# Router logits from high and low fp16 parts, computed beside the first shared-expert tiles

**Profiler page.** How to read it: one execution, slowest core, us unless ns; L and a number is a source line. 1 busy time by engine, 2 the same in 40 slices (tenths; PEclk the granted TensorE clock), 3 DMA queues, 4 the chain that set the end, 5 groups by cost and what they waited for, 6 DMA issues and landing times.

```text
span 1813.0 us, 45039 instructions
## 1 busy us (share of the span) xinstructions
PE 1663.3 (92%) x16182; PEld 1372.7 (76%) x16183; DVE 1314.6 (73%) x2636; ACT 831.7 (46%) x1634; POOL 711.8 (39%) x622
## 2 busy tenths in 40 slices
PE   3468888999999999979998999999999999999997
PEld 2446555676676676659997888899999999999886
DVE  2559878889989989868768877655555555555686
ACT  2135445455555555535553566444444444444442
POOL 1176576667767767633203675000000000000476
PEclk9779988999999999969999999999999999999998
DMA  7041201000000000022351676211111111111466
GB/s 215 26 129 35 85 25 44 21 38 20 19 20 19 19 38 19 19 98 91 114 181 65 210 266 205 71 47 52 46 46 46 52 46 48 50 46 46 140 199 177
DMA packets 101182, 142.20 MB, mean 78 GB/s; under 512 B 9720, under 2 KB 87880, under 8 KB 100680
## 3 DMA queue, kind: packets, MB, share of 16 engines
q1 hardware_dynamic: 92392, 118.87, 20.5%
q0 software_dynamic: 7872, 21.51, 3.7%
q10 hardware_dynamic: 832, 0.64, 0.1%
HBM read 87.62 MB, written 53.36 MB: 78 GB/s over the span
## 4 chain that ended last, share of the span: by engine, by line
PE 47%; DVE 4%; issue 2%; POOL 2%; DMA 1%; ACT 0%; POOLq 0%; DVEq 0%; SPq 0%; ACTq 0%
PE f_ps L1392 7%; PE f_ps L1394 7%; PE f_ps L1393 7%; PE f_y L1406 7%; PE f_y L1405 7%; PE f_y L1404 7%; POOL f_arena L1884 2%; PE f_t L1356 1%; DVE f_hl L1578 1%; PE f_logits L1363 1%; DVE f_hh L1576 1%; DMA out_dram<-f_arena 1%; PE f_pairs L1373 1%; DVE wr L1097 0%; DMA f_arena<-y_rows,slot 0%
## 5 line engine op out<-in xcount | busy, mean ns | idle before, releaser
L749 POOL TENSOR_TENSOR wr<-wr,head_of 128x1312 f16<-128x1312 f16 x130 | 305.6, 2370 | 142.0 <-DVE wr L816 142.0
L1485 ACT ACTIVATE f_hf<-f_ps,b1T_r,scale_r 128x256 f32<-128x256 f32 x384 | 195.7, 559 | 303.9 <-PE f_ps L1394 303.9
L1884 POOL DMA_INDIRECT f_arena<-y_rows,slot x82 | 86.2, 1051 | 601.5 <-DMA y_rows<-f_out 572.8
L1485 ACT ACTIVATE f_hf<-f_ps,b1T_s,scale_s 128x256 f32<-128x256 f32 (+1 forms) x336 | 168.8, 555 | 196.4 <-PE f_ps L1394 133.6
L1392 PE MATMUL f_ps<-f_xh,wr 128*128 128x256 f16 x768 | 209.3, 273 | 0.2 <-issue 0.2
L1404 PE MATMUL f_y<-wr,f_hh 128*128 x768 | 209.3, 273 | 0.0
L1394 PE MATMUL f_ps<-f_xh,wr 128*128 128x256 f16 x768 | 209.3, 273 | 0.0
L1406 PE MATMUL f_y<-wr,f_hl 128*128 x768 | 209.3, 273 | 0.0
L1393 PE MATMUL f_ps<-f_xl,wr 128*128 128x256 f16 x768 | 209.3, 273 | 0.0
L1405 PE MATMUL f_y<-wr,f_hh 128*128 x768 | 209.3, 273 | 0.0
L1392 PE MATMUL f_ps<-f_xh,w1s 128*128 128x256 f16 (+1 forms) x672 | 182.0, 273 | 7.6 <-DVE f_xl L1569 7.6
(11 more groups left out here) (287 smaller groups left out, 3758.9 us busy)
## 6 DMA issues: line engine op xcount, KB each, us to landing
f_arena<-in_L_ffn_W_r_dram SPq DMA_DIRECT2D x64, 512.0 KB, 5.0
slot_rows<-wr SPq DMA_DIRECT2D x16, 784.0 KB, 3.4
f_rows<-slot_rows SPq DMA_DIRECT2D x48, 256.0 KB, 2.7
y_rows<-f_out SPq DMA_DIRECT2D x48, 256.0 KB, 2.2
wr<-in_L_ffn_W_s_dram SPq DMA_DIRECT2D x16, 512.0 KB, 4.3
wr<-in_txt_dram SPq DMA_DIRECT2D x2, 2048.0 KB, 14.1
part_rows<-f_out SPq DMA_DIRECT2D x15, 256.0 KB, 2.2
f_arena<-part_rows SPq DMA_DIRECT2D x15, 256.0 KB, 4.1
```

The lines of the kernel that those rows point to most:

```text
L749: last = g.tensor_tensor(kbd[q][:, part], qk[q][:, 1, part].unsqueeze(1).to_broadcast([P, HG, SEQ]), head_of[:].unsqueeze(2).to_broadcast( ...
L1485: last = act.activation(hf[p % 2][:, j2, 0:cols], pair[p][:, j2, 0:cols], ACT.Gelu, bias=bias_of(2 * p + j2), scale=scale[:, 1:2])
L1884: g.indirect_dma_start(y[q][:, b], None, T["y"][:, :], bass.IndirectOffsetOnAxis(ap=T["slot"][:, which, t:t + 1], axis=0), bounds_check=NT ...
```

**Timings so far.**

| | before |
|---|---|
| median of 3 runs | 1812.04 us (1811.08 to 1812.92) |
| the profiled execution's own time | 1814.76 us |
| its span | 1813.0 us |
| PE busy | 1663.3 us, 92% |
| PEld busy | 1372.7 us, 76% |
| DVE busy | 1314.6 us, 73% |
| ACT busy | 831.7 us, 46% |
| POOL busy | 711.8 us, 39% |
| PE, share of the chain that ended last | 47% |
| mean granted clock | 0.966 |

**Task.**

```python
def _L0_ffn_ref(u, g_shared, W1_s, b1_s, W2_s, b2_s, g_routed, W1_r, b1_r, W2_r, b2_r, centroids):
    h_s = _experts_mlp(u, g_shared, W1_s, b1_s, W2_s, b2_s).sum(axis=-2)   # 2 shared experts, hidden 1024
    scores = jax.nn.sigmoid(u @ centroids)                                 # 8 routed experts
    gpk, i_topk = jax.lax.top_k(scores, K)                                 # K = 2
    gk = gpk / scores.sum(axis=-1, keepdims=True)
    routed_all = _experts_mlp(u, g_routed, W1_r, b1_r, W2_r, b2_r)
    routed_topk = jnp.take_along_axis(routed_all, i_topk[..., None], axis=2)
    h_r = (gk[..., None] * routed_topk).sum(axis=-2)
    return u + h_s + h_r
```

**Patch.** The centroids are scaled by a power of two and split into high and low fp16 parts in the attention stage. A block's logits are now six fp16 matmuls of 8 columns instead of two fp32 ones. For the first six tiles they take the tile's own parts `xh` and `xl` and are done in its first unit; these six pairs are no longer turned a second time. The other 15 pairs are turned in fp32 as before, from unit 2 on; ScalarE now writes a high fp16 part, and VectorE a low part (`pair_low`), before the logits. The order in which VectorE normalises the pairs is a new one (`MADE`): units 2 and 3 make three pairs. Score, choice, count, starts and gates come one unit earlier.

```diff
+                        link(dve.tensor_scalar(V.cent16[:, HI], V.cent, T["scale_s"][:, 5:6], None, ALU.mult))
+                        link(dve.scalar_tensor_tensor(V.cent16[:, LO], V.cent, T["scale_s"][:, 5:6], V.cent16[:, HI], ALU.mult, ALU.subtract))
...
+        other = self.b1[:] if self.router is None else self.router.rearrange("p k e -> p (k e)")
+        dve.tensor_reduce(big[:, 3:4], other, AX, ALU.max, apply_absolute_value=True)
...
-    SCORE_UNIT = (PAIRS + 1) // 2
-    COUNT_UNIT = 14
+    FLOW = 6
+    SCORE_UNIT = SHARED * (FLOW - 1)
+    COUNT_UNIT = SCORE_UNIT + 3
+    MADE = {0: (2, 3), 1: (6, 7), 2: (8, 9, 4), 3: (10, 11, 5), 4: (12, 13), 5: (14, 15), 6: (16, 17), 7: (18, 19), 8: (20,)}
+    FIRST_MADE = (0, 1)
+    ORDER = list(FIRST_MADE) + [k for m in sorted(MADE) for k in MADE[m]]
+    nth = lambda k: ORDER.index(k) + 1
...
-                def logits(k):
-                    pe.wait_ge(S["xT_ready"], k + 1)
+                def logits(k, high, low):
                     for n, t in enumerate(blocks_of(k)):
+                        own, rows_of = l_ps[:, t * EXPERTS:(t + 1) * EXPERTS], slice(n * P, (n + 1) * P)
                         for c in range(KD):
-                            mm = pe.matmul(l_ps[:, t * EXPERTS:(t + 1) * EXPERTS], xT[:, KD * n + c, :], V.cent[:, c, :], start=c == 0, stop=c == KD - 1)
+                            pe.matmul(own, high[:, c, rows_of], V.cent16[:, HI, c, :], start=c == 0, stop=False)
+                            pe.matmul(own, high[:, c, rows_of], V.cent16[:, LO, c, :], start=False, stop=False)
+                            mm = pe.matmul(own, low[:, c, rows_of], V.cent16[:, HI, c, :], start=False, stop=c == KD - 1)
                     mm.then_inc(S["logits_done"], 1)
 
-                def point(k):
-                    if 1 <= k <= PAIRS:
-                        logits(k - 1)
-                    if k < PAIRS:
-                        pe.wait_ge(S["xn_ready"], k + 1)
-                        for n, t in enumerate(blocks_of(k)):
+                def point(q):
+                    if 1 <= q <= PAIRS - FLOW:
+                        pe.wait_ge(S["pair_low"], q)
+                        logits(FLOW + q - 1, yh, yl)
+                    if 0 <= q < PAIRS - FLOW:
+                        pe.wait_ge(S["xn_ready"], nth(FLOW + q))
+                        for n, t in enumerate(blocks_of(FLOW + q)):
                             for c in range(KD):
-                                mm = pe.transpose(p_ps[:, (KD * n + c) * P:(KD * n + c + 1) * P], xn[:, t, c * P:(c + 1) * P], T["ident"][:])
+                                mm = pe.transpose(p_ps[:, c * TILE + n * P:c * TILE + (n + 1) * P], xn[:, t, c * P:(c + 1) * P], T["ident"][:])
                         mm.then_inc(S["pair_turned"], 1)
...
                     up(n, t, of_shared(u)[0], count_of(t) * P)
-                    if routing and n:
-                        point(2 * n - 1)
+                    if routing and u == 0 and t < FLOW:
+                        logits(t, xh, xl)
+                    if routing:
+                        point(2 * n - 4)
                     if routing and n == COUNT_UNIT:
                         count()
...
                     if routing:
-                        point(2 * n)
+                        point(2 * n - 3)
...
-                def pair_copied(k):
-                    if 0 <= k < PAIRS:
-                        n = KD * len(blocks_of(k))
-                        act.wait_ge(S["pair_turned"], k + 1)
-                        act.activation(xT[:, 0:n, :].rearrange("p k c -> p (k c)"), p_ps[:, 0:n * P], ACT.Copy).then_inc(S["xT_ready"], 1)
+                def pair_high(q):
+                    if 0 <= q < PAIRS - FLOW:
+                        n = P * len(blocks_of(FLOW + q))
+                        act.wait_ge(S["pair_turned"], q + 1)
+                        act.activation(yh[:, :, 0:n], p_ps[:].rearrange("p (k c) -> p k c", k=KD)[:, :, 0:n], ACT.Copy, scale=X_SCALE).then_inc(S["pair_high"], 1)
...
-                        pair_copied(2 * m - 1)
-                        for k in (2 * m, 2 * m + 1):
+                        pair_high(2 * m - 4)
+                        for k in MADE.get(m - 1, ()) if m else FIRST_MADE:
...
+                def pair_low(q):
+                    if 0 <= q < PAIRS - FLOW:
+                        n = P * len(blocks_of(FLOW + q))
+                        dve.wait_ge(S["pair_high"], q + 1)
+                        dve.scalar_tensor_tensor(yl[:, :, 0:n], p_ps[:].rearrange("p (k c) -> p k c", k=KD)[:, :, 0:n], X_SCALE, yh[:, :, 0:n],
+                                                 ALU.mult, ALU.subtract).then_inc(S["pair_low"], 1)
...
-                        for k in (2 * m + 2, 2 * m + 3):
+                        pair_low(2 * m - 4)
+                        for k in MADE.get(m, ()):
                             normed(k)
...
                         largest(t)(u)
+                        pair_low(2 * m - 3)
```

More of the change, by code:

```diff
@@ L81 @@
     FIELDS = (("h2", TT * D), ("stats", TT * 6), ("gap", TT), ("mean", TT), ("a", TT), ("ms", TT), ("r", TT), ("ar", TT), ("opa", TT),
-              ("nma", TT), ("inv_r", TT), ("minus_half", TT), ("cent", KD * EXPERTS), ("b2s", SHARED * D))
+              ("nma", TT), ("inv_r", TT), ("minus_half", TT), ("cent", KD * EXPERTS), ("cent16", KD * EXPERTS), ("b2s", SHARED * D))
     SIZE = sum(n for _, n in FIELDS)
@@ L94, in __init__ @@
         self.cent = view["cent"].rearrange("p (k e) -> p k e", k=KD)
+        self.cent16 = view["cent16"].bitcast(F16).rearrange("p (n k e) -> p n k e", n=2, k=KD)
         self.b2s = view["b2s"].rearrange("p (s d) -> p s d", s=SHARED)
@@ L475, in attention @@
         raw = [sb(f"at_raw{i}", [P, HID]) for i in range(Weights.PARTS)]
-        W = Weights(nc, ctx, A, T, "_s", w1s, w2s, SHARED, raw)
+        W = Weights(nc, ctx, A, T, "_s", w1s, w2s, SHARED, raw, V.cent)
         h2_p = [sb(f"h2_p{i}", [NPATCH, D]) for i in range(2)]
@@ L932, in step @@
                     if live and isinstance(s, int) and s == FIND_AT:
+                        dve.wait_ge(S["second_in"], 32)
                         W.find_largest(dve)
@@ L990, with __init__ @@
     PARTS = 4
-    def __init__(self, nc, ctx, A, T, which, w1, w2, count, raw):
+    def __init__(self, nc, ctx, A, T, which, w1, w2, count, raw, router=None):
         sb = lambda n, s, d=F32: ctx.enter_context(nc.sbuf_tensor(n + which, s, d))
         self.A, self.which, self.w1, self.w2, self.count = A, which, w1, w2, count
-        self.scale, self.b1, self.raw = T["scale" + which], T["b1" + which], raw
+        self.scale, self.b1, self.raw, self.router = T["scale" + which], T["b1" + which], raw, router
         self.top = sb("top", [P, self.PARTS * count])
         self.gain, self.gains = sb("gain", [P, KD]), sb("gains", [P, KD])
-        self.pair, self.big, self.big_all, self.power = (sb(n, [P, c]) for n, c in (("pair", KD), ("big", 3), ("big_all", 3), ("power", 3)))
+        self.pair, self.big, self.big_all, self.power = (sb(n, [P, c]) for n, c in (("pair", KD), ("big", 4), ("big_all", 4), ("power", 4)))
         self.links = 0
@@ L1071, in find_scales @@
         dve.tensor_scalar(scale[:, 3:4], big_all[:, 1:2], 2.0 ** 13, None, ALU.mult)
+        if self.router is not None:
+            dve.tensor_scalar(scale[:, 5:6], big_all[:, 3:4], 2.0 ** 13, None, ALU.mult)
+            dve.tensor_scalar(scale[:, 6:7], power[:, 3:4], 2.0 ** -13 / X_SCALE, None, ALU.mult)
         link(dve.scalar_tensor_tensor(scale[:, 4:5], power[:, 1:2], 2.0 ** -27, power[:, 2:3], ALU.mult, ALU.mult))
@@ L1129, in experts @@
     FIRST_PAIR_OUT = DIRECT
-    SCORE_UNIT = (PAIRS + 1) // 2
-    COUNT_UNIT = 14
+    FLOW = 6
[5 more added lines that the diff above has]
+    nth = lambda k: ORDER.index(k) + 1
+    assert sorted(ORDER) == list(range(PAIRS))
     blocks_of = lambda k: range(2 * k, min(2 * k + 2, TT))
@@ L1190, in experts @@
         order_i, start_i, padded_i = table((EXPERTS,), I32), table((NT,), I32), table((EXPERTS,), I32)
-        xT = table((4, P))
+        yh, yl = (table((KD * TILE // 2,)).bitcast(F16).rearrange("p (k c) -> p k c", k=KD) for _ in range(2))
         pair = [ctx.enter_context(nc.psum_tensor(f"f_ps{i}", [P, 2, TILE], F32)) for i in range(4)]
@@ L1198, in experts @@
                                  "y_done y_ready stored first_added added "
-                                 "patch_in consts links patch_links eps_done root_done xn_ready pair_turned xT_ready unbased base_ready xn_stored "
+                                 "patch_in consts links patch_links eps_done root_done xn_ready pair_turned pair_high pair_low unbased base_ready xn_stored "
                                  "base_stored logits_done scaled scored sel_ready counted counts_out starts_done slots_done gates_done").split()}
@@ L1232, in pair_out @@
                     if k >= EARLY:
-                        sp.wait_ge(S["xn_ready"], k + 1)
```

(38 more changed lines are left out.)

**Outcome.** Change in run time: +0.24%.

| | before | after |
|---|---|---|
| median of 20 runs each | 1809.93 us (1806.82 to 1815.51) | 1814.33 us (1808.65 to 1820.00) |
| ratio after to before, 95% interval | | 1.0024 (1.0014 to 1.0033) |
| the profiled execution's own time | 1814.76 us | 1814.10 us |
| its span | 1813.0 us | 1812.3 us |
| PE / PEld / DVE busy | 1663.3 / 1372.7 / 1314.6 us | 1646.8 / 1355.9 / 1322.9 us |

The changed kernel is 0.24% slower, 4.4 us. The attention stage, which the change hardly touches, differs from one profile to the next: the expert stage's first `up` starts at 793.7 us in the profile of before and at 790.3 us in that of after.

The account below looks back on a forecast made before the run. The prediction took TensorE to set the pace in the 16 units with the routing. A gross gain of 12.4 us less 5.5 us of new waits left 6.9 us, giving 1805.3 us, between 1799 and 1812.

Parts of the forecast that it names:

- a gain of 12.4 us: Routing units: gross gain on TensorE from cheaper logits (8.4 us), dropped turns (about 1.5 us) and the wait before tile 8 (about 2.5 us).
- 5.5 us of new waits: Routing units: TensorE waiting for VectorE, mainly 2 to 3 us each in units 2 and 3, plus some tenths elsewhere.
- 30 ns for one small fp16 matmul: Router logits on TensorE: price read from fp16 matmuls of 17 columns, 48 in 1.46 us; twelve make 0.37 us a pair.
- 0.44 us won on each pair: Router logits on TensorE: 0.81 us a pair falls to 0.37 us; 19 pairs behind unit 2 save 8.4 us.
- almost level: Even units: VectorE's 6.5 us from a tile's finish against TensorE's next 5.2 us of `up` and the point before it.
- some tenths: Units other than 2 and 3: small new TensorE waits, counted within the 5.5 us.
- A stall of 2 to 3 us: Units 2 and 3: a third pair and the patch statistics on VectorE stall TensorE by 2 to 3 us each.
- nothing is won: Up to unit 2: no gain from cheaper TensorE work, since VectorE's split sets that unit's start.
- way to the other side: Eight units: low-part waits of 1 us twice each plus a clock drop cost 16 us, giving 1816 us; slower had chance 0.09.
- The 2.5 us expected back before tile 8: Before tile 8: slot work one unit earlier recovers about 2.5 us of TensorE's 4.13 us wait behind VectorE and GpSimd.

**Why the prediction was wrong.**

The prediction was 1805.3 us, from a gain of 12.4 us less 5.5 us of new waits, 6.9 us in all, below a kernel that had taken 1812.04 us in three runs; over 20 runs it takes 1809.93 us, so 2 us of the distance to the forecast were in the starting point. Measured was not a gain but a loss of 4.4 us (ratio 1.0024, 1.0014 to 1.0033). The main cause is that TensorE now waits for the low parts, the fp16 remainders that VectorE has to make before TensorE can take a pair's logits, and that it waits at places where VectorE's program can't have them ready: six times, 9.1 us in the trace. With the first low part of each even unit moved ahead of the tile's finish (VectorE's scaling of the tile's result and adding of its rows) and nothing else the kernel took 1807.21 us (ratio to the kernel before 0.9993), with two pairs for three normalised in units 2 and 3 alone 1808.26 us (0.9992), and with both 1806.45 us (0.9981, 0.9965 to 0.9997), on the side of the forecast.

**The price of TensorE's work was nearly right.** The prediction read 30 ns for one small fp16 matmul and 0.44 us won on each pair. The trace shows 25 ns and 0.51 us (0.81 to 0.30 us). With that low part moved, units 6 and 7 have no wait and take 24.80 us for 26.53 us in the kernel before, which is four pairs at 0.51 us less the 0.30 us of a tile's logits.

**The step that failed is the 5.5 us of new waits.** The prediction asked only whether VectorE has time for its work before TensorE's next `up` is through, and left the order out: the waits for low parts alone came to 9.1 us. From 800 to 1000 us all of TensorE's waits went from 5.5 to 17.0 us, 11.5 us more. Their parts:

- *The finish ahead of the low part.* The prediction counted finish, low parts, normalising and largest values, 6.5 us, against 5.2 us of TensorE's next `up` and the turning before it, called them "almost level", and gave "some tenths" to the units without a third pair. But the first of the two low parts of an even unit is due right behind the tile's last matmul, and VectorE can only begin it after the finish, which itself waits for that matmul. So each even unit from 2 to 8 has a wait of 1.44 us, 5.8 us in all, even where VectorE has time: in unit 4 it had just been idle for 3.11 us. An order was read as a load. With the low part ahead of the finish the four waits are gone, and by the ratios that is worth 5.6 us.
- *The third pair beside the statistics.* A stall of 2 to 3 us was foreseen in each of units 2 and 3. There came 0.37 us and 2.97 us, 3.3 us for 4 to 6 us, so these stalls were not underrated. But they fell on one wait, not two: six normalisations took 4.55 us, where the kernel before has a row with four in 2.08 us, and the time behind the wait was not counted (below).
- *The start of unit 2.* The prediction had "nothing is won" up to there, since VectorE's split sets this start. That was nearly right: TensorE lost about 2.8 us of work there and stood for 2.96 us, where it had waited 0.62 us for ScalarE, so that unit 2 starts 0.6 us earlier (21.29 us for 21.88 us from the first `up`) than in the kernel before with the attention part alone.
- *The rest.* The wait before tile 8 grew by 0.85 us, and one of 0.78 us before unit 14 is gone.

**The clock was left out of the sum.** Lower clocks stood in the prediction as a way to the other side only. Behind both waits of some 3 us the granted clock was 0.50 and the work took longer: unit 2's `up`, its tile's logits and its turn took 7.22 us, and 5.92 us in the kernel in which two reductions of largest values were moved from unit 0 to unit 1, the wait was 1.50 us and the clock stayed 1.00, a loss of 1.3 us. In unit 4 it was 1.6 us: with two pairs for three, unit 4 took 15.37 us for 18.68 us, and only 1.71 us of that are the shorter wait. The prediction's way to the other side, a wait of 1 us twice a unit over eight units and a dropping clock, gave 1816 us and came near the measured 1814.33 us; there were six waits in place of sixteen, though, and the clock did a good part.

**The 2.5 us expected back before tile 8 did not come.** The wait there was 4.13 us and became 4.98 us. The prediction saw an unlucky overlap of the slot work with GpSimd. With the work one unit earlier it overlaps with the unit before instead, VectorE's conversions are stretched there (0.93 and 1.29 us for 0.48 and 0.75 us), and its backlog comes due at the same point. The earlier order also brings the gates, 3.6 us of VectorE, ahead of the split that tile 8 waits for (982.5 to 986.1 us); in the kernel before they begin right behind it, at 996.0 us. With the choice put back to its old units in the kernel with both moves, the wait was 4.14 us again, and units 12 to 15 took 49.47 us, against 49.61 us with it one unit earlier.

**Does the sum close?** The cheaper logits are worth 41 blocks at 0.255 us, 10.5 us, and the 12 blocks that are not turned again 2.9 us (0.24 us each), 13.4 us. The waits cost 11.5 us, the 0.18 us that a wait costs beyond its row (1.62 us for 1.44 us in units 6 and 7), at five more waits, 0.9 us, and the clock 2.9 us, 15.3 us. That is a loss of 1.9 us up to tile 8. Against the kernel before with the attention part alone, tile 8 starts 2.0 us later, so there the sum closes. Against the profile of the kernel before it starts 1.15 us later; that profile has a longer stretch of half clock in units 0 and 1 (22.72 us for 21.88 us), which is no part of the change. Of the measured 4.4 us the profiles show 2.7 us from the first `up` to the end (1022.0 for 1019.3 us). The 1.5 us of them behind the start of tile 8 are 0.6 us in its first unit (12.8 for 12.2 us, with a longer half clock behind the wait of 4.98 us), 1.5 us at the very end, where TensorE waits 6.1 us for 4.6 us on VectorE, which waits for the gathers of the routed rows, and 0.7 us less of waits between. The wait at the end was 4.6 to 6.7 us over eight kernels, without an order that goes with the change. How much of the rest is the attention part (ratio 1.0008, 0.9993 to 1.0022, when it was added alone) stays open.

**What to carry to other kernels.**

When an engine is given a new product for another to wait on, write down for each one what stands in front of it in the producer's program, and what that itself waits for. A finish that waits for the consumer's last matmul, followed by the product that the consumer needs next, is a wait of both their lengths each time, even on an engine with idle time. And work that is taken out of a stretch whose end is set elsewhere turns into idle time, which can cost more than it won: here about 2.8 us of TensorE's work taken out ahead of unit 2 made that unit start 0.6 us earlier, and the half clock behind the new wait cost 1.3 us.

**What the runs showed of the hardware.**

- TensorE's granted clock stayed 1.00 (2.4 GHz) after waits of 1.26, 1.50 and 1.58 us, and was 0.50 (1.2 GHz) after waits of 2.96 and 2.97 us and also after one of 2.00 us, at 832 us in the kernel in which two reductions of largest values were moved to unit 1. How long it stays low does not go by the wait's length: after the same wait of 2.96 us the same work took 7.22 us in the changed kernel and 8.85 us in the one with the low part moved and two pairs for three, for 5.92 us at full clock.
- A weight load and a matmul of 8 columns in fp16 follow each other every 25 ns. The Trainium skill's page "TensorE: Matmul & The Clock Gate", section "Back-to-back issue gap", gives about 25 ns as the issue floor for 1 to 64 columns; the trace agrees.
- A wait costs more than the idle time in its row: units 6 and 7 took 26.42 us with one wait of 1.44 us and 24.80 us without it, 1.62 us.
- VectorE's normalisation of one block took 0.34 us (four in 1.37 us from 857.31 us) with GpSimd idle, and 0.76 us (six in 4.55 us from 838.16 us) with GpSimd's adds beside it for most of that time, from 837.77 us for 3.82 us. The Trainium skill's page "SBUF — State Buffer", section "SBUF: two separate sides", describes an exclusive lock of a port pair that VectorE and GpSimd share; the stretched rows fit that, and no run here takes GpSimd's work away to show it.
